# Loops of the first gather, the message layers, the sorts, degrees, norms and feed-forward stages written out, in a graph and mixture kernel on one Trainium2 core

## The edit

Every `with engine.Fori(a, b) as i` of the parts named in the title becomes `for i in range(a, b)`, so that the turns, windows, groups and pairs stand one after the other in the instruction stream, with constants in their place where register arithmetic was. The window registers of `windows_of` stay, since their values come from data. The loops of the last mixture's attention (L1364, L1649) stay as they are. No computing instruction is added, removed or resized.

```diff
@@ Sort.dve, Sort._place
-        with dve.Fori(0, NT // 2) as i:
+        for i in range(0, NT // 2):
             for j in range(2):
                 counted(i * 2 + j, j)
...
-        with dve.Fori(0, NT // 2) as i:
+        for i in range(0, NT // 2):
             placed(i * 2, 2)
@@ Aggregate.dve
         if more_turns:
-            with dve.Fori(0, more_turns) as i:
+            for i in range(0, more_turns):
                 turn(i, False)
                 more(i)
-        with dve.Fori(more_turns, turns - 1) as i:
+        for i in range(more_turns, turns - 1):
             turn(i, False)
@@ Ffn.sp, .pe, .act, .dve (one of four)
-        with pe.Fori(0, NG) as g:
+        for g in range(0, NG):
             up(g, 0)
@@ Norm.groups
-        with eng.Fori(0, NG // 2) as i:
+        for i in range(0, NG // 2):
@@ Degree.dve
-        with dve.Fori(0, self.pairs) as i:
+        for i in range(0, self.pairs):
@@ Layers.act, Layers.pool
-            with pool.Fori(0, self.g.turns) as i:
+            for i in range(0, self.g.turns):
                 for s in range(S):
                     self.g.pool_set(nc, pool, l * self.g.turns + i, s)
@@ Layers.pe
-            with pe.Fori(0, self.TILES) as i:
+            for i in range(0, self.TILES):
                 for s in range(S):
                     self.a.pe_set(nc, pe, l * self.g.turns + i, s, l == 0)
                 own(l, i)
-            with pe.Fori(self.TILES, self.g.turns) as i:
+            for i in range(self.TILES, self.g.turns):
@@ first_sums, act, pool and pe
-                    with pool.Fori(0, g.turns) as i:
+                    for i in range(0, g.turns):
                         for s in range(S):
                             g.pool_set(nc, pool, i, s)
```

More of the change, by code:

```diff
@@ L450, in group @@
                 hold(sp)
-        with sp.Fori(0, NG - 1) as g:
+        for g in range(0, NG - 1):
             group(g)
@@ L503, in act @@
         hold(act)
-        with act.Fori(0, NG) as g:
+        for g in range(0, NG):
             for e in range(E):
@@ L516, in dve @@
         hold(dve)
-        with dve.Fori(0, NG) as g:
+        for g in range(0, NG):
             dve.wait_ge(self.base_here, (g + 1) * 16)
@@ L897, in pe @@
         pair(0, True, False)
-        with pe.Fori(1, self.pairs) as i:
+        for i in range(1, self.pairs):
             pair(i, False, False)
@@ L1790, in sp @@
         load(1, 1, 0)
-        with sp.Fori(1, NT // 2) as i:
+        for i in range(1, NT // 2):
             for j in range(2):
@@ L2079, in turn @@
                             a.pe_set(nc, pe, i, s, False)
-                    with pe.Fori(0, NT // 2) as i:
+                    for i in range(0, NT // 2):
                         for j in range(2):
@@ L2085, in _ @@
                     add.pe(nc, pe, NT // 2, 0)
-                    with pe.Fori(NT, g.turns) as i:
+                    for i in range(NT, g.turns):
                         turn(i)
```

2 lines of the change are left out of this document (removed).

## What the kernel has to compute

```python
edge_index = jnp.stack([src, dst])
x = x + L0_gnn(layernorm(x), edge_index, edge_weight)     # 100,000 edges, 6,250 nodes of 256
x = x + L0_moe(layernorm(x))                              # 8 experts, top 2, gelu
x = x + L1_mpnn(layernorm(x), edge_index, edge_attr_4)    # five message layers
x = x + L1_gat_moe(layernorm(x), edges2)                  # attention scores route 4 experts

def L0_gnn(x, edge_index, w):
    row, col = edge_index
    agg = segment_sum(x[col] * w[:, None], row)
    return relu((x + agg) @ W1 + b1) @ W2 + b2

def L1_mpnn(x, edge_index, edge_attr):      # the same layer five times
    norm = dinv[row] * dinv[col]            # dinv = deg ** -0.5
    for l in range(5):
        edge_fea = concat([edge_attr[:, 3:] @ ew1[l], edge_attr[:, 0:3] @ ew2[l]])
        agg = segment_sum(norm[:, None] * (h[row] + edge_fea), col)
        h = relu(concat([h, agg], 1) @ mlp_w[l] + mlp_b[l])
        h = batchnorm(h)                    # and relu, but for the last layer
    return h
```

## The kernel as it stood

| | us |
|---|---|
| median of 3 runs | 14316.38 |
| lowest, highest run | 14275.82, 14320.24 |
| the profiled execution, its own time | 14220.56 |
| its span in the trace | 14218.8 |

### Profiler output for the unedited kernel

How to read it: one execution, slowest core, us unless ns; L and a number is a source line. 1 busy time by engine, 2 the same in 40 slices (tenths; PEclk the granted TensorE clock), 3 DMA queues, 4 the chain that set the end, 5 groups by cost and what they waited for, 6 DMA issues and landing times. The chain is left out here.

```text
span 14218.8 us, 158198 instructions
## 1 busy us (share of the span) xinstructions
PE 7586.1 (53%) x34918; PEld 5503.2 (39%) x34919; DVE 6529.1 (46%) x18936; ACT 1314.3 (9%) x3588; POOL 7369.4 (52%) x7692
## 2 busy tenths in 40 slices
PE   0002355552139677765655465555554655378877
PEld 0002344431026444444544344444443444233355
DVE  7336544411015356654444344434443444345566
ACT  0000000001001100001000100010001000123342
POOL 5772466635740255564666566656665666445400
PEclk9999866675569788877776777677776766578988
DMA  1000233211000133322333233323332333211203
GB/s 58 20 1 1 71 91 91 82 43 48 2 7 21 57 81 83 82 73 63 88 87 87 67 87 87 87 69 86 88 87 67 85 88 87 58 21 21 23 11 102
DMA packets 518785, 873.35 MB, mean 61 GB/s; under 512 B 180375, under 2 KB 355656, under 8 KB 517579
## 3 DMA queue, kind: packets, MB, share of 16 engines
q0 software_dynamic: 323968, 674.90, 18.6%
q1 hardware_dynamic: 194635, 196.60, 4.4%
HBM read 771.76 MB, written 105.62 MB: 62 GB/s over the span
## 5 line engine op out<-in xcount | busy, mean ns | idle before, releaser
L308 POOL DMA_INDIRECT p_layers_place<-nodesC,p_layers_idx x4160 | 3942.5, 948 | 2937.6 <-issue 1573.7
L393 PE MATMUL p_layers_bank<-p_layers_hots,p_layers_place 128*128 128x128 f32 x16640 | 3366.7, 362 | 2863.4 <-DVE agg L379 1513.9
L393 PEld LDWEIGHTS p_layers_bank<-p_layers_hots,p_layers_place 128*128 128x128 f32 x16640 | 2869.0, 257 | 3452.7 <-issue 1933.9
L379 DVE TENSOR_TENSOR agg<-agg,p_layers_bank 128x256 f32 x4160 | 1751.5, 421 | 2282.3 <-issue 858.9
L369 DVE TENSOR_SCALAR p_layers_hots<-iota,p_msg_edges 128x128 f32<-128x128 f32 x3328 | 997.6, 363 | 759.9 <-issue 599.8
L308 POOL DMA_INDIRECT p_gather_rows<-xn,p_gather_idx x832 | 788.3, 947 | 822.7 <-ACT p_gather_idx L302 578.6
L263 POOL DMA_INDIRECT listC<-h x782 | 777.1, 994 | 526.1 <-issue 253.0
L393 PE MATMUL p_agg_bank<-p_agg_hot,p_gather_rows 128*128 128x128 f32 x3328 | 685.9, 374 | 594.2 <-DVE agg L379 372.9
L263 POOL DMA_INDIRECT listA<-h x782 | 812.7, 1039 | 344.4 <-issue 341.0
L263 POOL DMA_INDIRECT listD<-recD,rowD x512 | 493.1, 963 | 785.3 <-issue 785.3
L393 PEld LDWEIGHTS p_agg_bank<-p_agg_hot,p_gather_rows 128*128 128x128 f32 x3328 | 602.8, 271 | 677.9 <-issue 373.6
(11 more groups left out here) (387 smaller groups left out, 8125.2 us busy)
## 6 DMA issues: line engine op xcount, KB each, us to landing
p_layers_place<-nodesC,p_layers_idx POOLq DMA_INDIRECT x4160
nodesC<-p_layers_place SPq DMA_DIRECT2D x24, 896.0 KB, 4.7
part_y<-rows SPq DMA_DIRECT2D x21, 896.0 KB
agg<-part_y SPq DMA_DIRECT2D x18, 896.0 KB, 10.3
p_gather_rows<-xn,p_gather_idx POOLq DMA_INDIRECT x832
x<-p_ffn_acc SPq DMA_DIRECT2D x14, 896.0 KB, 4.1
listA<-h POOLq DMA_INDIRECT x782
listC<-h POOLq DMA_INDIRECT x782
```

The lines of the kernel that those rows point to most:

```text
L308: nc.gpsimd.indirect_dma_start(out=self.rows[s][:, u, :], out_offset=None, in_=self.table, in_offset=bass.IndirectOffsetOnAxis(ap=self.idx ...
L379: nc.vector.tensor_tensor(to, to, prod, ALU.add).then_inc(self.added[u], 1)
L393: ins = nc.tensor.matmul(self.bank[u][:, f * P:(f + 1) * P], self.g.rows[s][:, u, f * P:(f + 1) * P], self.hot[s][:, u, :], start=True, st ...
```

## Timing with the edit

The kernel now needs 2.4% less time.

| | before | changed |
|---|---|---|
| median of the runs, us | 14306.77 (4 runs, 14275.82 to 14320.24) | 13955.49 (4 runs, 13944.96 to 13962.26) |
| ratio, 95% interval | | 0.9757 [0.9739, 0.9775] |
| span of the profiled execution | 14218.8 | 13943.2 |
| busy PE, DVE, POOL, us | 7586.1, 6529.1, 7369.4 | 7572.9, 6250.7, 7384.4 |

The account below looks back on a forecast made before the run. Waits bound it: POOL's gathers pause for DVE, whose sequencer steps at 0.70 us while POOL issues. 310 + 73 + 78 + 250 + 30 = 741 us off 14220.56 gives 13,480; with 96 carried over, said 13,550, range 12,750 to 14,200.

Parts of the forecast that it names:

- What bounds the kernel: Whole kernel: waits decide; while POOL issues indirect DMAs, DVE's sequencer steps at 0.70 us after some 7 us in the layers.
- rival A: Whole kernel: slow spells vanish or nearly so, if only register instructions fill the buffer; 12,360 profiled, about 12,450; chance 0.20.
- the fit: DVE beside POOL: instructions fill a 75-step buffer draining one step per 0.70 us; computing ones weigh 2.67 steps, others one.
- Layers after the first: Message layers after the first: a turn falls from 24.6 to 23.1 us by the formula, 310 us over 208 turns.
- a grace of 10.3 us: Layers after the first: time DVE runs quick before its buffer fills, 10.3 us after the change, 7.0 before.
- Rival B: Layers: nothing changes, as PE's untouched matmuls may bring on the slow spells; 14,220 to 14,310; chance 0.06.
- First layer: First message layer: POOL's run grows from 5.6 to 7.1 gathers, a turn falls by 1.4 us, 73 us in all.
- First sums: First sums: the same 1.5 us a turn as in the layers, over 52 turns, 78 us.
- Phase 2: Sorts and degrees beside POOL's scatters: sort C's counts and place pairs speed up; 250 us taken, 100 least, 320 most.
- the degrees keep their 241 us: Phase 2: the degrees, following sort C, take the same 241 us as before the change.
- The rest: Norms, back edges of loops and the first sort: 30 us, between 0 and 60.
- Rival C: DVE's straight code: fetching new blocks competes with POOL's descriptors; at 4.83 us a block 240 us slower, 14,550; chance 0.08.

Follow-up runs that it names:

- e16: Changed kernel with POOL stopped after 312 scatters of phase 2 until DVE has the degrees' counts; 13839.88 us, ratio 0.9682.
- e5: Changed kernel with fewer matmuls (8, 4, 1) in later steps of the degrees, and extra DVE memsets or waits in some; 13900.4 us in one run.
- e1: Kernel before with only DVE's turns (first sums and message layers) written out; 14116.54 us, ratio 0.9885.
- e3: Changed kernel with one matmul of 256 columns per chunk in place of two of 128, operands exchanged; 13710.58 us, ratio 0.9604.
- e14: Changed kernel with two already met waits behind each chunk's matmuls on PE; 14021.35 us, one run.
- e4: Changed kernel with sort D ahead of the degrees on DVE and PE; 13831.46 us, ratio 0.9681.
- e9: Changed kernel with POOL's later list A scatters in phase 2 moving 64 rows each in place of 128; 13960.52 us.
- e15: Changed kernel with two already met waits behind each sum on DVE; 14029.04 us, one run.

## Review

### Why the prediction was right or wrong

**What bounds the kernel** was read rightly as far as it went: instructions of the other engines beside POOL's stream are slow, and only while POOL issues. e16 shows it with 44.8 against 3.1 us a step. That computing instructions cost as well, the point against rival A, is right for PE: 2.8 us for a matmul and its weight load in e5. What a computing instruction of DVE costs, 2.67 steps in the fit, no run shows.

**Layers after the first, the step that failed: 310 us forecast, 89 to 147 measured.** The prediction balanced DVE's sets against POOL's gathers as if DVE alone ended a run. Its part about DVE came out even better than said (a grace of 10.3 us was forecast; in the changed kernel no register instruction of DVE is slow). POOL stopped nevertheless, and with DVE's turns alone cured (e1) layers 2 to 5 gained 27 to 85 us. PE's 64 matmuls and 64 weight loads a turn (counted as the trace records them), which the change does not touch, stood nowhere in the sum; with half of them (e3) a layer takes 34 us less and runs of 16 and 20 gathers appear. That PE's count bears on the layers is thus shown. That late words of PE end all the runs of 12 is argued from the timeline, and e14, with 32 waits more on PE for 0.1 us a turn, speaks for less than that.

The prediction's runs of 12.6 gathers are nearly those seen (12 in most), but by luck: it had them end by a DVE that crawls. The mean is 10.7, and a stop costs 2.9 us over the usual gap, not 2.4: 20.0 + 16/10.7 x 2.9 = 24.3, against the 24.2 measured and the 23.1 forecast. Rival B named PE, with a chance of 0.06 and for "nothing changes". PE bears on the layers besides DVE and not instead of it, since e1 gains too.

**First layer: 73 forecast, 50 to 71 measured**, and e1 shows that DVE's turns alone bring it (1313.8). DVE has 67 computing instructions a turn there, against 32 in the later layers, so it may be the first to be full, and the balance of the prediction would hold where its assumption did. No run tests this.

**First sums: 78 forecast, 17 to 40 measured.** The term was carried over from the layers, and so was its fault.

**Phase 2: 250 forecast, 38 to 73 measured.** The place pairs take 8.4 us, within the 7 to 14.4 given. The sum used 14.4, and so the sort gained more than counted: it ends at 710 where it ended at 1109, 399 us sooner, against the 290 forecast. The failing step is "the degrees keep their 241 us". That row was measured where POOL had only 62 us left to issue. Moved 400 us forward, they stood in POOL's stream for 450, and took 583. The prediction even held the price in its hands, since it counted a computing instruction as 2.67 steps of 0.70 us: 32 of PE's a step at that are 60 us. e4 and e16 give back 130 and 121 us of it.

**The rest: 30 forecast.** The first scatter comes 11 us sooner, the attention 26 to 33. The feed-forward stages and the first mixture were priced at nothing and took 1972 and 1973 us in the two kernels, from the first scatter of list C (2801.8 and 2743.6) to the first of list D beside the norm of the messages (4773.8 and 4716.3).

**Code.** The queues for code went from 138 and 44 packets to 385 and 251. That is 454 packets more for 49,309 instructions more, about 109 each, near the 128 that the prediction counted with. Rival C did not happen: in the changed kernel's stretch 6600 to 7700, beside POOL's gathers, DVE is never idle for over 0.14 us before one of its 726 one-hots, half of its computing instructions there, and the 48 steps of 3.1 us in e16, without POOL and with 32 fresh instructions of PE each, leave no place for a wait of 2.7 us a block. The Trainium skill, "Runtime: NRT & Kernel Launch", section Instruction fetch mechanics, says that code is fetched ahead in sequence and that the crossing of a block is mostly hidden. These rows agree.

**The 96 us carried over** from the profiled execution to the median belonged to the kernel before alone. The changed kernel's profiled execution (13944.96 us) lies 10.5 us under its median, that of before lay 86 under the final one. Of the 351 us measured, 276 are seen in the two first profiles.

### What to carry to other kernels

Where one engine slows the others' posting of instructions, count the instructions of every engine in the ring, waits and weight loads too, and ask which comes next when the first is relieved; here each half of the change gave about half of the gain. A stage that a faster one lets start sooner must be priced by what runs beside it in its new place, and here an order of two stages was worth a third of the whole unrolling. Halving PE's instructions alone, with DVE still in loops, made things worse by 4.6% in one run. The stops of an engine that disturbs may also be the others' rest, so a wait that looks like pure loss is worth a run before it is counted as gain.

### What the runs showed of the hardware that was not expected

- Beside indirect DMAs issued back to back, 16 matmuls with their weight loads run in the same 1.9 us as without (changed kernel, e16), but PE's semaphores follow each other at a distance that goes with the matmuls between them: 44.8, 22.4 and 11.2 us for 16, 8 and 4 (e5), and up to 84 us after the matmul (changed kernel). The engine looks idle and done, and the waiting engine shows "remote" or "issue".
- This does not go with the rows of each DMA: with 64 in place of 128 rows a scatter took the same time and the steps stayed at 44.8 us (e9).
- Waits that are met already are not free in the layers: 32 a turn cost 0.1 to 0.2 us a turn, on PE and on DVE alike (e14, e15, one run each).
- What in the chip stands between POOL's DMAs and the other engines' posting, no view of these runs names, and no run was made on it.
